# Two tables of expert sums in place of four, with one scatter with addition in flight at a time

**Profiler page.** How to read it: one execution, slowest core, us unless ns; L and a number is a source line. 1 busy time by engine, 2 the same in 40 slices (tenths; PEclk the granted TensorE clock), 3 DMA queues, 4 the chain that set the end, 5 groups by cost and what they waited for, 6 DMA issues and landing times. The chain is left out here.

```text
span 1365.4 us, 45238 instructions
## 1 busy us (share of the span) xinstructions
PE 1068.8 (78%) x17751; PEld 813.1 (60%) x17759; DVE 869.2 (64%) x2159; ACT 666.5 (49%) x1671; POOL 548.0 (40%) x997
## 2 busy tenths in 40 slices
PE   6788997999889987799728999965789873776640
PEld 4567776566567776499714777743477663444420
DVE  4767866455679875733444667637878857973325
ACT  5356665222557775166532555543467784342210
POOL 1656510350166410533155555201666410377860
PEclk9899998899879999899957999987899985785555
DMA  7555501920356502123216444110555521503328
GB/s 217 170 174 173 163 4 35 340 78 1 104 175 172 168 25 119 47 86 91 64 51 200 134 149 151 35 64 12 170 173 174 160 70 39 216 16 52 52 36 307
DMA packets 116637, 159.27 MB, mean 117 GB/s; under 512 B 15632, under 2 KB 93520, under 8 KB 115664
## 3 DMA queue, kind: packets, MB, share of 16 engines
q1 hardware_dynamic: 108240, 146.97, 34.0%
q0 software_dynamic: 8192, 9.45, 3.6%
HBM read 106.76 MB, written 49.59 MB: 115 GB/s over the span
## 5 line engine op out<-in xcount | busy, mean ns | idle before, releaser
L685 DVE TENSOR_REDUCE a_m<-psum 128x4 f32<-128x512 f32 x512 | 329.0, 685 | 125.7 <-PE psum L583 59.2
L727 ACT ACTIVATE a_pt<-psum 128x512 f32<-128x512 f32 x512 | 294.2, 601 | 179.7 <-PE psum L616 176.4
L575 PE MATMUL psum<-t_q,t_k 32*128 32x128 bf16 x4096 | 178.1, 224 | 8.7 <-issue 4.2
L575 PEld LDWEIGHTS psum<-t_q,t_k 32*128 32x128 bf16 x4096 | 126.8, 96 | 59.2 <-issue 37.2
L625 PE MATMUL psum<-a_pt,v_x 128*32 128x128 f32 x4096 | 149.8, 285 | 6.7 <-issue 5.4
L568 PE MATMUL psum<-t_k,t_q 32*128 32x128 bf16 x2048 | 117.0, 227 | 31.4 <-DMA t_q<-thirds 12.7
L625 PEld LDWEIGHTS psum<-a_pt,v_x 128*32 128x32 f32 x4096 | 110.5, 113 | 22.6 <-issue 9.3
L772 POOL CAST max_parts<-a_m 128x16 bf16<-128x16 f32 x128 | 25.4, 198 | 232.9 <-DVE a_m L685 232.7
L616 PE MATMUL psum<-a_mt,minus_sb 32*128 32x128 bf16 x2048 | 109.7, 222 | 4.1 <-issue 4.1
L568 PEld LDWEIGHTS psum<-t_k,t_q 32*128 32x128 bf16 x2048 | 75.0, 93 | 38.4 <-DMA t_q<-thirds 15.3
L616 PEld LDWEIGHTS psum<-a_mt,minus_sb 32*128 32x128 bf16 x2048 | 80.4, 98 | 19.0 <-issue 6.2
(11 more groups left out here) (288 smaller groups left out, 2545.9 us busy)
## 6 DMA issues: line engine op xcount, KB each, us to landing
t_k<-thirds SPq DMA_DIRECT2D x128, 256.0 KB, 3.5
t_q<-thirds SPq DMA_DIRECT2D x128, 256.0 KB, 3.5
thirds<-gates SPq DMA_DIRECT2D x58, 384.0 KB, 4.2
sum_rows<-zero_row SPq DMA_DIRECT2D x1, 8448.0 KB, 30.6
end_sums<-sum_rows SPq DMA_DIRECT2D x16, 512.0 KB, 10.2
w_up<-in_f_up SPq DMA_DIRECT2D x1, 4096.0 KB, 16.7
slots_x<-zero_row SPq DMA_DIRECT2D x2, 1536.0 KB, 10.1
e_xb<-slots_x SPq DMA_DIRECT2D x48, 64.0 KB
```

Of the source, the lines that this page charges most:

```text
L575: nc.tensor.matmul(turned_bank[job % 3][:, j * P:(j + 1) * P], keys[r, g % 3, half, j, within(t)], queries[r, g % 3, half, j, within(t)], ...
L685: nc.vector.reduce_max(m[:, t % 2, 4 * r:4 * r + 4], score_bank[job % 3].rearrange("p (h k) -> p h k", h=4), AX).then_inc(maxed, 1)
L727: nc.scalar.activation(pt[:, t % 2, 4 * r:4 * r + 4, :].rearrange("p h q -> p (h q)"), turned_bank[job % 3], ACT.Exp, scale=scale).then_in ...
```

**Starting point.**

- time, median of 2 runs: 1365.03 us (1364.34 to 1365.72)
- profiled execution, its own time: 1367.3 us
- its span in the trace: 1365.4 us
- PE busy: 1068.8 us (78%)
- DVE busy: 869.2 us (64%)
- ACT busy: 666.5 us (49%)
- POOL busy: 548.0 us (40%)
- scatters with addition (L1833): x32, 50.7 us, 1584 ns each
- zeroing of sum_rows (L1117): x1, 8448.0 KB, 30.6 us to landing
- loads of the tables (L1956): x16, 512.0 KB each, 10.2 us to landing

**Reference program.**

```python
# layer 3, feed-forward: E = 64 experts, TOP_K = 8, CAPACITY = 64, I = 64
w, idx = jax.lax.top_k(probs, TOP_K)
w = (w / jnp.sum(w, axis=-1, keepdims=True)).astype(x.dtype)
...
slot = jnp.minimum(pos, CAPACITY)
buf = jnp.zeros((E, CAPACITY + 1, H), x.dtype).at[e_flat, slot].set(x[tok])
gu_e = jnp.einsum('ech,ehf->ecf', buf, expert_gate_up_w)
act = _silu(gu_e[..., :I]) * gu_e[..., I:]
out_e = jnp.einsum('eci,eih->ech', act, expert_down_w)
y = out_e[e_flat, slot] * w_flat[:, None]
y = jnp.where((pos < CAPACITY)[:, None], y, jnp.zeros_like(y))
y = y.reshape(T, TOP_K, H).sum(axis=1)
return (y + shared).reshape(B, S, H)
...
x = x + _L3_ffn_ref(_layernorm(x, axis=-1), ...)
```

**Patch.** There are two tables in place of four, one for each half of the partitions, and all pairs add into the same two; the constant `region`, which holds the first row of each table, no longer alternates. Scatter y now waits for scatter y-1 to land. `finish` loads and adds two tables (8 loads of 512 KB, 8 additions), and the zeroing DMA writes half the bytes.

```diff
-SUMS = 4
+SUMS = 2
 SUM_PITCH = NT + 1
...
                 y = n - AHEAD
                 if y >= 0:
                     pool.wait_ge(ys_ready, done(y, XB))
-                    if y >= 2:
-                        pool.wait_ge(scattered[y % 2], 16 * (y // 2))
+                    if y >= 1:
+                        pool.wait_ge(scattered[(y - 1) % 2], 16 * ((y - 1) // 2 + 1))
                     nc.gpsimd.indirect_dma_start(c.sum_rows[:, :],
                                                  bass.IndirectOffsetOnAxis(ap=c.sum_idx[:, y:y + 1], axis=0),
                                                  ys[:, y % 2, :], None, compute_op=ALU.add).then_inc(scattered[y % 2], 16)
...
-    f["region"] = ((np.arange(P)[:, None] // 64 + 2 * (np.arange(32)[None, :] % 2)) * P * SUM_PITCH).astype(np.float32)
+    f["region"] = np.ascontiguousarray(np.broadcast_to(np.arange(P)[:, None] // 64 * P * SUM_PITCH, (P, 32))).astype(np.float32)
```

**Outcome.** New time over old: 1.0226, so slower.

The changed kernel took 1397.64 us (1394.8 and 1400.49) against 1365.03 us; the ratio is 1.0226, with a 95% interval from 1.0153 to 1.0299. It is slower by 2.3%, 26 us more than the 1371.5 us predicted and outside the range of 1364 to 1378 us. Whether it is slower by more than 2% is not settled, as the interval begins at 1.5%. The profiled execution took 1394.8 us, with a span of 1392.6 us.

The account below looks back on a forecast made before the run. The prediction took GpSimd's issuing to bound the expert loop before and each scatter's landing after. It summed 1365 + 20 (loop) - 13 (final sum) - 0.5 (zeroing) = 1371.5 us, range 1364 to 1378.

Parts of the forecast that it names:

- GpSimd bounds the loop before: Expert loop before: GpSimd issues gather (0.98 us) and scatter (1.59 us) back to back, scatters 3.19 us apart.
- the landing bounds it after: Expert loop after: GpSimd must wait for each scatter's landing, 3.42 us from the start of its issue.
- the gather fits into the wait: Expert loop after: the gather (0.98 us) runs while GpSimd waits for the landing, adding nothing to the 3.65 us interval.
- GpSimd needs about 0.25 us from the landing to the next scatter: Expert loop after: restart of 0.25 us added to 3.4 us of landing, 3.65 us from scatter to scatter.
- the 113 us of the forecast: Expert loop after: 31 intervals of 3.65 us, against 93.0 us before, a loss of about 20 us.
- The final sum, 13 us less: Final sum after the loop: half the bytes save 10.8 us and two additions fewer 2.5 us, together 13 us.
- Both parts of the forecast: Final sum: 10.8 us saved by loading half the bytes, 2.5 us by two additions fewer behind the last part.
- The 1334.7 for the first bytes: Final sum before: estimated time of the first bytes, 21.5 us ahead of the last; half of that was the saving.
- The zeroing, at most 1 us: Layer 0: zeroing of the tables halves beside other work, gaining at most 1 us; the sum counts 0.5 us.
- intervals below 4.3 us: Expert loop: slower by over 2% would need scatter intervals above 4.3 us, chance 0.03; within 2% had 0.96.

**Why the prediction was wrong.**

The cause of the slowdown: every scatter now waits for the one in front, and GpSimd starts it 4.15 us after that one instead of 3.0, so the expert loop takes 128.6 us instead of 93.0, 35.6 us more. With this wait alone, and four tables kept, the loop took 128.0 us and the kernel 1406.8 us (ratio 1.0253, 1.019 to 1.0315). The halved final sum gives back 13.0 us, and 22.6 us are left. About half a microsecond of each step is not the landing but a scatter that starts late after it: with the two waits ahead of it exchanged the loop took 112.0 us.

- **That GpSimd bounds the loop before, and that the landing bounds it after: right.** Before, GpSimd issued without a break up to the last gather, and a landing took 3.42 us, longer than the 3.19 us of issuing a gather and a scatter. After, VectorE, released by the same landing, runs 3.44 us after the scatter's start.
- **That the gather fits into the wait: right.** In the changed kernel it ends 1.20 us before the next scatter starts.
- **That GpSimd needs about 0.25 us from the landing to the next scatter: wrong, and this is the step that failed.** The prediction took 3.4 us for the landing and 0.25 us for the restart, 3.65 us an interval and 113 us for the loop; it was 4.15 and 128.6 us, some 15.5 us more. From VectorE's write, which the same landing releases, to the next scatter it was 0.61 us on average, and that makes 11 us of the miss. The landing was seen by VectorE after 3.54 us on average (median 3.49), which makes the other 4 us; 1.4 of these are a single late landing. The 0.30 us ahead of each issue was read from rows in which a long DMA instruction ran in front. The changed kernel writes the wait for VectorE first and the wait for the landing second. In its trace all 32 scatters wait for VectorE's writes alone, and the 31 waits for a landing are instructions of their own (line 1832, 17 ns each); each scatter behind one starts 0.71 to 0.75 us after the start of that wait. With the two waits exchanged and nothing else, 31 of the 32 scatters wait for the landing themselves, the scatter starts 0.12 us after VectorE's write on average, the loop takes 112.0 us, and the kernel takes 1374.17 us beside 1369.63 for the kernel before, where the changed one took 1395.52 beside 1369.19. So which wait the scatter's instruction holds is shown to be the cause of the late start. Why is not shown; a reading that fits these runs is that GpSimd can't prepare the scatter's instruction while it stands at a separate wait. The old trace fits too: at its end a scatter waited for VectorE's write, a wait that it held itself, and at 1321.29 it started 0.28 us after that write was done. That the loop with the exchanged waits came within 1 us of the 113 us of the forecast is in part luck: the landing took 0.1 us longer than forecast, the restart 0.13 us less.
- **Rivals that fell.** GpSimd doesn't learn late of a landing: a memset placed between the wait and the scatter ran from 0.10 us before to 0.02 us after VectorE's write, and with SyncE waiting in its place the loop was still 129.6 us. Nor does VectorE's write beside it hold the scatter up: the last scatter of the changed kernel, at 1363.74, came 4.10 us after the one in front, at 1359.64, with VectorE idle from 1359.72 on (its last write started at 1359.01).
- **The final sum, 13 us less: right.** It took 19.7 us where it had taken 32.7; with only the final sum cut to two tables it took 19.8 us. Both parts of the forecast held: the last load had landed 13.15 us after the first was issued, before 23.53, which is 10.4 us less (forecast 10.8), and two additions fewer behind it are 2.5 us. The 1334.7 for the first bytes was an estimate that no trace or run shows, and 1 us late: they moved at about 1333.7, so half of the time between the first and the last would have been 11.3 us.
- **The zeroing, at most 1 us: right.** It landed after 18.2 us in place of 30.6, and the issues of zeroing ended sooner (L315, the next to issue, began 21.9 us after the first zeroing, before 34.5), but the next stage's first load of keys (`t_k`) was no sooner. Before and after, the queue of SyncE in layer 0:

```profile
238.30 5.12 SPq L1117 DMA_DIRECT2D slots_x<-zero_row  x2
...
272.78 25.24 SPq L315 DMA_DIRECT2D thirds<-last_values  x6
354.48 1.95 SPq L332 DMA_DIRECT2D t_k<-thirds  x3
```

```profile
241.21 4.98 SPq L1117 DMA_DIRECT2D slots_x<-zero_row  x2
...
263.12 37.83 SPq L315 DMA_DIRECT2D thirds<-last_values  x6
357.41 1.94 SPq L332 DMA_DIRECT2D t_k<-thirds  x3
```

  From the first zeroing to that load are 116.2 us in both.
- **The range was too narrow for another reason too.** It rested on two runs, 1.4 us apart. Over thirteen later runs the kernel before took 1363.9 to 1379.2 us, and the first scatter of the changed kernel came at 1235.1 in one trace and at 1232.1 in another. When the changed kernel was timed again, beside seven runs of the kernel before, it was 26.3 us slower; loop and final sum explain 22.6 us of it, a ratio of 1.0165. That is under 2%, as the prediction had it for intervals below 4.3 us; the 2.3% of the first runs also contain the later start of the loop, 4.5 us between the two traces. The other 4 us lie within the uncertainty (1.0143 to 1.028), and their cause stays open. Two tables by themselves don't seem to be it: with the waits exchanged, the kernel with two tables had its first scatter at 1228.4 and took no longer than its loop and final sum account for.

No run here shows which part of GpSimd does the waiting. The landing of the scatter issued at 1259.71 was seen by VectorE 3.44 us after the start of its issue, which is 1.85 us after the end of the issue (1.59 us).

**What to carry to other kernels.**

When a change turns a wait that was never the last into the one that sets the pace, the gaps in the old trace don't price the resumption: look which wait the waiting instruction itself holds and which stands ahead of it, and try the long wait as the one that it holds. This is shown here for an indirect DMA of GpSimd only, where the order of two lines was worth 16.6 us of the loop. And a round trip that every step has to wait for sets the pace of the whole loop, even if it is only a little longer than a step was (3.42 against 3.19 us). It costs most at the end, where steps had been shorter: the last six intervals had a mean of 2.2 us and now take over 4.

**What the runs showed of the hardware.**

- An indirect DMA of GpSimd started 0.69 us after the start of a short instruction in front (a memset of 0.10 us or of 0.31 us), and 0.30 us after the end of a longer one (0.98 or 1.59 us). Behind the last five memsets of 0.10 us it was 0.65 us. What is done in that time isn't shown.
- Of two waits written ahead of a scatter, the trace shows the first held by the scatter's instruction and the second as an instruction of its own, 17 ns, in 31 of 31 cases, both in the changed kernel and with the waits exchanged.
- The order of these two waits changed the time to the scatter's start from 0.6 to 0.1 us on average (0.61 in the changed kernel, 0.12 with the waits exchanged), counted from the write of VectorE that the same landing released.
- A scatter with addition of 128 rows was seen landed by VectorE 3.3 to 3.8 us after the start of its issue in nearly all intervals, with another in flight or without. One interval of the changed kernel, ahead of the first scatter with no gather in front, was 5.53 us, and 5.25 us in its second trace, as the landing was seen only after 4.96 and 4.69 us. With the wait alone such an interval, of 4.88 us, came sixteen intervals sooner, and with SyncE waiting it was 5.36 us. In each of the four the profile has one packet of the queue q8, which it calls `instruction`. In the kernel with the waits exchanged that packet fell into an interval of 3.66 us, so that it is the cause is not shown.
